# Latent attention with one head's 64 rows per matmul, two heads side by side, and row maxima by relu of a difference

### What does this kernel compute?

```python
h = layer_norm(x)                                  # (4, 1024, 128)
q = rope((h @ w_down_q.T) @ w_up_q.T)              # 16 heads, 64 wide
k = rope((h @ w_down_kv.T) @ w_up_k.T)
v = (h @ w_down_kv.T) @ w_up_v.T
attn = softmax(einsum('bhqd,bhkd->bhqk', q, k) / 8)
out = einsum('bhqk,bhkd->bhqd', attn, v) @ w_out.T + x
# then: mixture of experts, causal attention, quantised linear maps
```

### What does the change do?

The operands are no longer placed: q_hi, k_hi, q_lo and k_lo of a pair hold head 0 in rows 0 to 63 and head 1 in rows 64 to 127, and a score is four matmuls of 64 rows (the fourth for the shift), issued so that those of the two heads alternate. The maximum over two halves of the keys, a and b, is taken as the maximum of b + relu(a - b): a matmul with the difference of the key halves, a relu on ScalarE, a matmul with the second half, and one addition with maximum on VectorE. The projection keeps the rest of the latents in rows of its own (three matmuls of 64 rows, two chunks side by side). There are four score banks; the sums and outputs of a chunk use the three shared ones. GpSimd keeps all additions, and for the first pairs takes a few steps of the rotation and the rest.

```diff
-    q_hi_twice = [[sb(f"q_hi_twice{p}{h}", [P, S], F32R) for h in range(2)] for p in range(AHEAD)]
-    k_hi_lo = [[sb(f"k_hi_lo{p}{h}", [P, S], F32R) for h in range(2)] for p in range(AHEAD)]
-    q_lo_shift = [[sb(f"q_lo_shift{p}{h}", [P, S], F32R) for h in range(2)] for p in range(2)]
-    k_hi_one = [[sb(f"k_hi_one{p}{h}", [P, S], F32R) for h in range(2)] for p in range(2)]
-    uses = bank_uses()
+    q_hi, k_hi, q_lo, k_lo = ([sb(f"{n}{p}", [P, S], F32R) for p in range(AHEAD)] for n in ("q_hi", "k_hi", "q_lo", "k_lo"))
+    hi_parts, lo_parts = (q_hi, k_hi), (q_lo, k_lo)
+    shift_rows = [sb(f"shift_rows{p}", [P, S], F32R) for p in range(2)]
+    minus_one = sb("minus_one", [P, P], F32R)
+    k_diff = [sb(f"k_diff{p}", [P, QC], F32R) for p in range(2)]
+    above = [sb(f"above{i}", [P, QC]) for i in range(ABOVE)]
...
-            for h in range(2):
-                sp.dma_start(raw(q_hi_twice[wide][h], own[h]), q_hi[own[h]]).then_inc(kept_placed[h], 16)
-            for h in range(2):
-                sp.dma_start(raw(q_hi_twice[wide][h], other[h]), q_hi[own[h]]).then_inc(kept_placed[h], 16)
...
-                sp.dma_start(raw(k_hi_lo[wide][h], own[h]), k_hi[own[h]]).then_inc(kept_placed[h], 16)
-            sp.wait_ge(lo_done, 2 * m + 1)
-            for h in range(2):
-                sp.dma_start(raw(k_hi_lo[wide][h], other[h]), rot[1][own[h]]).then_inc(lo_placed[h], 16)
...
-                sp.dma_start(raw(q_lo_shift[p][h], own[h]), q_lo[own[h]]).then_inc(rest_placed[h], 16)
-                sp.dma_start(raw(k_hi_one[p][h], own[h]), k_hi[own[h]]).then_inc(rest_placed[h], 16)
...
+            pool.wait_ge(hi_done, o + 1)
+            pool.tensor_tensor(lo_parts[o][0][:], rot[o][:], hi_parts[o][0][:].bitcast(F32), ALU.subtract).then_inc(lo_done, 1)
+        for o in range(2):
+            pool.wait_ge(swapped_in[o], 32 * (1 + o))
+            pool.tensor_tensor(rot[o][:], rot[o][:], t.cos[:], ALU.mult).then_inc(cos_done, 1)
...
+        def keep_above(m, k, h):
+
+            i = place[m, k, h]
+            bank = wait_filled(act, "diff", m, k, h)
+            wait_above_free(i)
+            act.activation(above[i % ABOVE][:], bank, ACT.Relu).then_inc(emptied("diff", m, k, h), 1)
...
+        def difference(m):
+
+            dve.wait_ge(hi_done, 2 * (m + 1))
+            if m >= 2:
+                wait_filled(dve, "half", m - 2, TT - 1, 0) if m > 2 else dve.wait_ge(half_full, 2 * TT)
+            k = k_hi[m % AHEAD]
+            dve.tensor_tensor(k_diff[m % 2][:], k[:, 0:QC].bitcast(F32), k[:, QC:].bitcast(F32), ALU.subtract).then_inc(k_diff_done, 1)
...
-            dve.tensor_reduce(maxima[:, c, j:j + 1], ps_p[:, bank], AX.X, ALU.max).then_inc(prep_read[bank], 1)
...
+        def maximum(m, k, h):
+            bank = wait_filled(dve, "half", m, k, h)
+            wait_emptied(dve, "diff", m, k, h)
+            to = above[place[m, k, h] % ABOVE][:]
+            dve.tensor_tensor_reduce(to, bank, to, 1.0, LOWEST, ALU.add, ALU.max,
+                                     shift_tm[m % 2][:, h * TT + k:h * TT + k + 1]).then_inc(emptied("half", m, k, h), 1)
...
+        def project(m, o):
+
+
             w = slice(m * P, (m + 1) * P)
-            pe.matmul(ps_p[:, bank], t.w_hi[o][:, w], t.c_parts[o][:, at], start=True, stop=False)
-            pe.matmul(ps_p[:, bank], t.w_lo[o][:, w], t.c_parts[o][:, at], start=False, stop=True).then_inc(prep_full[bank], 1)
-
-        def scores(n, u, h):
-            p, wide = n % 2, n % AHEAD
+            banks = [free_bank("project", m, o, c) for c in range(NQC)]
+            parts = ((t.w_hi[o], t.c_hi[o]), (t.w_lo[o], t.c_hi[o]), (t.w_hi[o], t.c_lo[o]))
+            for i, (weights, latents) in enumerate(parts):
+                for c, (bank, full) in enumerate(banks):
+                    last = pe.matmul(bank, weights[own[c], w], latents[own[c], c * QC:(c + 1) * QC],
+                                     start=(i == 0), stop=(i == len(parts) - 1))
+                    if i == len(parts) - 1:
+                        last.then_inc(full, 1)
...
+        def score(n, u, h, part):
+
+
+            p = n % AHEAD
             c, k = divmod(u, TT)
             i = 2 * (UNITS * n + u) + h
-            bank = i % BANKS
-            if i >= BANKS:
-
-                pe.wait_ge(exp_done, i - BANKS + 1)
-            if u == 0:
-                if h == 0:
-                    pe.wait_ge(shift_in, 32 * (n + 1))
-                pe.wait_ge(lo_placed[h], 16 * (n + 1))
-                pe.wait_ge(rest_placed[h], 32 * (n + 1))
+            into = score_bank(i)
+            if part == 0 and i >= SCORE_BANKS:
+
+                pe.wait_ge(exp_done, i + 1 - (SCORE_BANKS if i < 2 * UNITS * LAST + SCORE_BANKS - 1 else SCORE_BANKS - 1))
+            if part == 1 and u == 0:
+                pe.wait_ge(lo_done, 2 * (n + 1))
+            if part == PRODUCTS - 1 and u == 0:
+                pe.wait_ge(shift_in, 32 * (n + 1))
             q, keys = slice(c * QC, (c + 1) * QC), slice(k * P, (k + 1) * P)
-            pe.matmul(ps_s[:, bank], k_hi_lo[wide][h][:, keys], q_hi_twice[wide][h][:, q], start=True, stop=False)
-            pe.matmul(ps_s[:, bank], k_hi_one[p][h][:, keys], q_lo_shift[p][h][:, q], start=False, stop=True).then_inc(qk_done, 1)
+            weights, moving = ((k_hi[p][own[h], keys], q_hi[p][own[h], q]), (k_lo[p][own[h], keys], q_hi[p][own[h], q]),
+                               (k_hi[p][own[h], keys], q_lo[p][own[h], q]), (minus_one[own[h], :], shift_rows[n % 2][own[h], q]))[part]
+            last = pe.matmul(ps_s[:, into], weights, moving, start=(part == 0), stop=(part == PRODUCTS - 1))
+            if part == PRODUCTS - 1:
+                last.then_inc(qk_done, 1)
...
-            pe.matmul(ps_p[:, bank], q_hi_twice[wide][h][:, k * P:(k + 1) * P], k_hi_lo[wide][h][:, c * QC:(c + 1) * QC],
-                      start=True, stop=True).then_inc(prep_full[bank], 1)
...
+        def diff(m, k, h):
+            wait_keys(m, k)
+            bank, full = free_bank("diff", m, k, h)
+            pe.matmul(bank, queries(m, k, h), k_diff[m % 2][own[h], :], start=True, stop=True).then_inc(full, 1)
+
+        def half(m, k, h):
+            bank, full = free_bank("half", m, k, h)
+            pe.matmul(bank, queries(m, k, h), k_hi[m % AHEAD][own[h], QC:], start=True, stop=True).then_inc(full, 1)
...
+        def block(n, b):
+
+
+            u = 2 * b
+            first, middle, last = maxima_in(n, b)
+            if b in PAIR_PROJECT_AT and n + 2 < PAIRS:
+                project(n + 2, PAIR_PROJECT_AT[b])
+            score(n, u, 0, 0)
+            for x in first:
+                diff(*x)
+            score(n, u, 0, 1)
+            for x in first:
+                half(*x)
+            score(n, u, 0, 2)
+            score(n, u, 1, 0)
+            score(n, u, 0, 3)
+            score(n, u, 1, 1)
+            score(n, u + 1, 0, 0)
+            score(n, u, 1, 2)
+            score(n, u + 1, 0, 1)
+            score(n, u, 1, 3)
+            for x in middle:
+                diff(*x)
+            for x in middle:
+                half(*x)
+            score(n, u + 1, 0, 2)
+            score(n, u + 1, 1, 0)
+            score(n, u + 1, 0, 3)
+            score(n, u + 1, 1, 1)
+            for x in last:
+                diff(*x)
+            score(n, u + 1, 1, 2)
+            for x in last:
+                half(*x)
+            score(n, u + 1, 1, 3)
+            for before in (2, 1):
+                if UNITS * n + u >= before:
+                    weigh(*divmod(UNITS * n + u - before, UNITS))
```

More of the change, by code:

```diff
@@ L311, in project_inputs @@
     return s
[L314 to L365, removed]
@@ L387 @@
-LAST_SUMMED = 3
[L388 to L400, removed]
+BLOCKS = UNITS // 2
+BANKS = 3
+SCORE_BANKS = 4
+AHEAD = 3
+ABOVE = 3
+PRODUCTS = 4
+LAST = PAIRS - 1
+LAST_CHUNK = 2 * PAIRS - 1
+LAST_SUMMED = 3
+PAIR_PROJECT_AT = {1: 0, 2: 1}
+FIRST_PROJECT_AT = {2: 0, 4: 1}
+FIRST_TAKE_AT = {3: 0, 5: 1}
+TAKE_AT, HI_AT = (2, 4), (8, 11)
+SUMS_AT, OUT_AT, TURN_AT = (1, 5), (3, 7), 6
@@ new lines, with tiles_in, maxima_in @@
+LAST_SUMS_AT, LAST_OUT_AT = (1, 4), (3, 6)
+SCALE_AT, LAST_SCALE_AT = (5, 13), (5, 10)
+def tiles_in(n, b):
+    if n == 0:
+        return [(1, k) for k in ((), (0,), (1,), (2,), (3,), (4, 5), (6, 7), ())[b]]
+    if n == 1 and b == 0:
+        return [(2, 0), (2, 1)]
+    after = TT * (n + 1) + b + 1
+    return [divmod(after, TT)] if n < LAST and after < TT * PAIRS else []
+def maxima_in(n, b):
+    tiles = tiles_in(n, b)
+    first = [(m, k, 1) for m, k in tiles[:1]]
+    middle = [(m, k, h) for m, k in tiles[1:] for h in (1, 0)]
+    last = [(m, k, 0) for m, k in tiles[:1]]
+    return first, middle, last
@@ new lines, in maxima_order, with sums_at, chunk_done_in @@
+def maxima_order():
+    order = [(0, k, h) for k in range(TT) for h in (1, 0)]
+    for n in range(PAIRS):
+        for b in range(BLOCKS):
+            order += [x for part in maxima_in(n, b) for x in part]
```

(223 more changed lines are left out.)

400 lines of the change are left out of this document (119 added, 281 removed).

### What did one profiled run look like?

One profiled execution on the slowest core, in us unless ns is written; L12 is line 12 of the kernel. 1 busy time (PEld: TensorE's weight loads), 2 busy tenths in 40 slices (PEclk: granted clock), 3 DMA queues, 4 the chain that ended last, 5 costly groups with the idle time before them and its releaser, 6 DMA issues. The chain is left out here.

```text
span 613.0 us, 6924 instructions; the slowest of 8 cores (603.9 to 613.0 us)
## 1 busy us (share of the span) xinstructions
PE 532.9 (87%) x2306; PEld 281.7 (46%) x2306; DVE 430.9 (70%) x814; ACT 277.4 (45%) x462; POOL 331.6 (54%) x158
## 2 busy tenths in 40 slices
PE   2775897898799899999989989999987997999985
PEld 1543453454355445445534535554444564444553
DVE  4666679468958956965975995762289567887575
ACT  3454453444344544534444534535433215888421
POOL 6700666675867887797797798897905000000000
PEclk9957999898999999999999999999998799999999
DMA  8282922531451451351251233000000000000000
GB/s 206 63 202 91 211 88 68 131 108 37 111 126 70 103 139 68 82 141 68 70 120 62 75 91 68 1 1 1 0 1 1 1 2 0 1 1 1 3 0 17
DMA packets 15957, 40.27 MB, mean 66 GB/s; under 512 B 3617, under 2 KB 6049, under 8 KB 15922
## 3 DMA queue, kind: packets, MB, share of 16 engines
q1 hardware_dynamic: 15922, 39.83, 25.2%
HBM read 6.20 MB, written 0.26 MB: 11 GB/s over the span
## 5 line engine op out<-in xcount | busy, mean ns | idle before, releaser
L609 POOL TENSOR_TENSOR prob_sum<-prob_sum,probs 128x1024 f32<-128x1024 f32 x92 | 240.0, 2609 | 50.3 <-ACT probs L683 43.1
L683 ACT ACTIVATE probs<-ps_s 128x512 f32<-128x512 f32 x256 | 143.9, 599 | 130.8 <-PE ps_s L863 122.4
L755 DVE TENSOR_REDUCE maxima<-ps_p 128x1 f32<-128x512 f32 x224 | 144.7, 680 | 80.2 <-PE ps_p L902 80.1
L871 PE MATMUL ps_o<-probs,v_tm 128*64 128x512 f32 x512 | 126.6, 616 | 0.0
L862 PE MATMUL ps_s<-q_hi_twice,k_hi_lo 128*128 128x512 f32 x256 | 109.2, 426 | 5.1 <-DMA q_lo_shift<-shift_fm 3.1
L902 PE MATMUL ps_p<-k_hi_lo,q_hi_twice 128*128 128x512 f32 x224 | 91.6, 427 | 19.9 <-DVE maxima L755 18.6
L863 PE MATMUL ps_s<-q_lo_shift,k_hi_one 128*128 128x512 f32 x256 | 101.8, 398 | 0.0
L902 PEld LDWEIGHTS ps_p<-k_hi_lo,q_hi_twice 128*128 128x128 f32 x224 | 41.9, 187 | 70.0 <-DVE maxima L755 36.1
L609 POOL TENSOR_TENSOR prob_sum<-probs 128x1024 f32<-128x1024 f32 x16 | 38.8, 2424 | 63.6 <-ACT probs L683 63.4
L1736 POOL TENSOR_TENSOR rest_fm<-h_fm_e,x_fm 128x256 f32<-128x256 f32 x2 | 1.4, 725 | 131.4 <-DVE h_fm_e L1765 131.4
L862 PEld LDWEIGHTS ps_s<-q_hi_twice,k_hi_lo 128*128 128x128 f32 x256 | 48.7, 190 | 37.9 <-issue 21.1
(11 more groups left out here) (274 smaller groups left out, 641.3 us busy)
## 6 DMA issues: line engine op xcount, KB each, us to landing
swapped<-rot SPq DMA_DIRECT2D x30, 256.0 KB, 2.4
q_hi_twice<-swapped SPq DMA_DIRECT2D x28, 256.0 KB, 4.0
k_hi_lo<-rot SPq DMA_DIRECT2D x16, 256.0 KB, 3.7
q_lo_shift<-rot SPq DMA_DIRECT2D x16, 256.0 KB, 4.8
k_hi_lo<-swapped SPq DMA_DIRECT2D x14, 256.0 KB, 3.7
k_hi_one<-swapped SPq DMA_DIRECT2D x14, 256.0 KB, 5.1
q_hi_twice<-q_hi_twice SPq DMA_DIRECT2D x4, 256.0 KB, 4.2
x_tm<-in_x SPq DMA_DIRECT2D x2, 256.0 KB, 3.6
```

Source lines behind the costliest of these rows:

```text
L609: pool.tensor_tensor(prob_sum[c][:], first[:], probs[u % 4][:], ALU.add).then_inc(added, 1)
L683: act.activation(probs[u % 4][:, h], ps_s[:, i % BANKS], ACT.Exp, scale=DH ** -0.5).then_inc(exp_done, 1)
L755: dve.tensor_reduce(maxima[:, c, j:j + 1], ps_p[:, bank], AX.X, ALU.max).then_inc(prep_read[bank], 1)
L871: last = pe.matmul(ps_o[own[h], :], t.v_tm[:, k], probs[u % 4][:, h], start=(k == 0), stop=(k == TT - 1))
```

### How long did it take before?

| | before |
|---|---|
| device time, median of 3 | 613.92 us (613.47 to 614.04) |
| span of the profiled execution, slowest core | 613.0 us |
| TensorE busy | 532.9 us (87%) |
| VectorE busy | 430.9 us (70%) |
| ScalarE busy | 277.4 us (45%) |
| GpSimd busy | 331.6 us (54%) |
| 257 to 317 us: TensorE, VectorE, ScalarE, GpSimd busy | 53.9, 48.0, 28.1, 50.8 us of 60 |

### What was expected?

The prediction took GpSimd's work as the limit, 42 us a pair of heads instead of 46.7: 613.9 us - 33 (seven pairs) - 4 (start) = 577, plus 2 for chains of waits, gives 579 us, range 562 to 602 us.

### Did it help?

Change in run time: +2.5%.

The changed kernel took 629.9 us (median of 4) beside 613.7 us: 1.0252 times the time before, with a 95% interval of 1.0210 to 1.0294. The prediction was 579 us. The ratios leave disturbed runs out while the medians do not, and of experiment 6 a single undisturbed run, 592.4 us, is all there is to compare.

The account below looks back on a forecast made before the run.

Parts of the forecast that it names:

- The two halves run side by side: Attention scores on TensorE: 128 matmuls of 64 rows take 14.7 us a pair as before, maxima fall from 7.4 to 3.7 us.
- The rival, by which two weight loads do not fit in one slot: TensorE's scores take 29.4 us, a pair about 55 us, the kernel about 675 us; chance of slower by over 0.2%: 0.09.
- GpSimd becomes the limit at 42 us a pair, so pairs save 4.7 us: Attention: GpSimd keeps its 39.5 us, plus gaps and slower additions; seven pairs save 7 x 4.7 = 33 us.
- The 39.5 us for GpSimd: Attention: GpSimd's 14 additions of 2.6 us and two scalings of 1.5 us fill some 39.5 us of a pair.
- 46.7 us a pair as the starting point: Attention before the change: one pair of heads takes (434.8 - 201.1) / 5 = 46.7 us between copies of the output sums.
- TensorE waits mostly on VectorE's maxima: Attention before the change: TensorE's waits are mostly on VectorE's 32 maxima of 680 ns a pair.
- 2 us for chains of waits: Whole kernel: 2 us added to the forecast for chains of waits in the new fixed order.
- ScalarE's relus, which its idle time holds: Attention: ScalarE gains 16 relus of 0.60 us, 9.6 us a pair, which fit in its idle time.
- VectorE's maxima: Attention: VectorE exchanges 21.8 us of maxima a pair for 16 x 0.69 = 11.0 us.
- The last pair gains little: Last pair of heads in attention: it has no maxima, so it gains little.
- The start gains 4 us: Start of the kernel: waits on placed operands go away, saving some 4 us.

Follow-up runs that it names:

- experiment 6: Changed kernel with GpSimd's additions of the second to seventh probability tile of each chunk on 32 of 512 columns; 592.4 us, a single undisturbed run.

### Why was the prediction wrong?

The main cause of the slower kernel is two waits in the new fixed order, and not the matmuls of 64 rows. First, ScalarE reaches its copies of the rotated q and k before VectorE has rotated them, and stands there 3.1 and 4.5 us a pair with exponentials and relus queued behind. It stood at such copies before as well, 5.4 us a pair, but TensorE worked on; now TensorE's next maximum waits for a relu of ScalarE, and TensorE stops with it, up to 3.3 us (read from the trace; no run took the relus off that path). Second, the last pair of heads has only three score banks, so one head of every second unit computes its scores alone. With the copies two and one units later alone, the time ratio fell from 1.025 to 1.010; with a fourth bank alone, to 1.018; with both it fell to 0.993 (0.991 to 0.996), slightly faster than before, and still some 31 us above the forecast of 579 us.

- **The two halves run side by side: right.** Matmuls of the two heads start within 0.01 us, in slots of 0.23 us. The Trainium skill, page "TensorE: Matmul & The Clock Gate", Part 3 on packing small matmuls, says that tiles on different rows of the array run concurrently; the trace agrees. The rival, by which two weight loads do not fit in one slot and the halves run one after the other, fell. In the one pair that finds maxima but rotates nothing, the change brought 44.5 to 40.4 us. That these 4.1 us are close to the 4.7 us forecast is luck: the 4.7 us came from a limit on GpSimd that the next point refutes.
- **GpSimd becomes the limit at 42 us a pair, so pairs save 4.7 us: wrong, and this is the step that failed.** Pairs 2 to 5 took 52.0 to 53.0 us where they had taken 49.4. With GpSimd's additions cut to 32 columns, which brought its busy time from 41 to 15 us in such a pair, they still took 46.2 us, and the two last pairs did not change by more than 0.2 us. The 39.5 us for GpSimd was a correct sum of durations, but a lower bound that sets no pace. What sets it is TensorE with its waits in the fixed order. The prediction had counted TensorE's scores and maxima and left out the weighing of the values, whose 64 matmuls start in twos every 0.43 us, 13.8 us a pair. With 18.4 us for scores and maxima and 3.4 us for sums and outputs, an estimate from the distances between starts in the traces, TensorE has some 36 us of work in the pair without rotation (which took 40.4 us) and with the projection some 37 us in the others, so waits of 5 us would already have used up the 42 us. They were longer: in pair 4 TensorE's idle time grew from 3.5 to 7.5 us, and its busy time, which counts modelled ends, fell only from 45.95 to 44.65 us.
- **46.7 us a pair as the starting point: a mean over unlike pairs.** It runs from within pair 2 to within the last. Pairs 0 and 1 took 55.9 and 54.4 us, pairs 2 to 5 49.4, pair 6 44.5 and the last 33.0. To come to 42 us, pairs 2 to 5 would have had to save 7.4 us each and not 4.7. The prediction also said that TensorE waits mostly on VectorE's maxima; the row that it read shows the reverse, VectorE waiting 80.1 us for TensorE, and only another row of the page has TensorE's wait, 18.6 us.
- **2 us for chains of waits: mis-sized.** Pairs 0 to 5 together took 16.4 us more than before on the slowest cores, where a gain was forecast. Moving the two copies gave back 2.3 to 3.2 us in each of pairs 2 to 5, and cutting the rotation to 64 columns, which shortens what the copies wait for, 3.4 to 6.7 us.
- **ScalarE's relus, which its idle time holds: right in length (0.60 us each), wrong in effect.** Idle time over a pair says nothing of whether the engine is free when its turn comes. The relu now links TensorE's next difference to ScalarE, so a stop of ScalarE for a copy is a stop of TensorE after one matmul.
- **VectorE's maxima: right.** 0.69 us each and half as many. But VectorE's busy time in pair 4 fell only from 38.0 to 33.5 us, as the rotation got longer: its sin step from 1.2 to 2.4 us, the cos step from 2.0 to 2.8 us. With GpSimd's additions cut the sin step was 1.22 us again, while the maxima, with one operand in PSUM, took 0.69 us either way. The Trainium skill, page "SBUF — State Buffer", section "Who interferes with whom", says that a VectorE instruction with two inputs in SBUF contends with a GpSimd one that reads SBUF, and one with at most one SBUF input, outside the 2-port modes, does not; the trace agrees.
- **The last pair gains little: wrong.** It took 41.4 us against 33.0, with no maxima and no rotation in it. The bank for sums and outputs had been taken from the four of the scores. Given back, the pair took 35.0 us. Of the remaining 2 us the trace shows 1.1: TensorE stands that long for the output that GpSimd scales, and in the kernel before it doesn't.
- **The start gains 4 us: about right.** 3.7 us between the slowest cores, 2.1 us between the middle ones of the eight.

What stays open: after both repairs, pairs 2 to 5 take 49.6 to 50.1 us, no better than the 49.4 us before, although TensorE's maxima need half the slots. In pair 4 of that kernel TensorE no longer waits for a relu; its waits are 2.7 us for GpSimd's scaled outputs and 3.2 us for banks that VectorE has yet to read. Cutting the rotation to 64 columns leaves 45.7 to 48.7 us, cutting the additions 46.2 us; what separates these from the 40.4 us of the pair with no rotation and projection, whether the projection's own waits or the rotation's place in the order, was not tried alone.

### What carries over to other kernels?

When a change takes work off one engine and moves the rest into a fixed order, the sum per engine is only a lower bound; ask, for each operation that waits on another engine, what stands behind it in the same queue. An engine with 40% idle time (ScalarE was busy 30.8 of 52.1 us in pair 4) can still be where everything stops. Matmuls of half the rows give back their time only while two of them have banks to write to, so count the banks per pair of matmuls, also in the last round where one is lent out.

### What did the runs show of the hardware?

TensorE doesn't start matmuls in the written order between the two halves of its rows: in the last pair with four banks, head 1's first score matmul, written behind three of head 0, started with head 0's first (both at 440.6 us), and writing them in alternation, with three banks, changed the pair by only 0.3 us. A matmul that waits for a bank does hold up those written behind it, in the other half too: in that alternation head 0's second matmul started at 446.25 us, together with head 1's first, which had waited, and 0.93 us after head 0's first. A VectorE operation with two SBUF operands on 64 columns took 0.22 us alone and 2.27 us when it started behind a GpSimd addition of 2.38 us, so making it shorter doesn't free it. A stop of TensorE of 3.3 us was followed by 6.8 us at 1.2 GHz; that pair took 0.6 to 1.0 us longer than its neighbours with 3.4 us at this level.
